# A four-layer block on one core: the windowed attention rewritten in the form of the first attention

**Profile.** One profiled execution on the slowest core, in us unless ns is written; L12 is line 12 of the kernel. 1 busy time (PEld: TensorE's weight loads), 2 busy tenths in 40 slices (PEclk: granted clock), 3 DMA queues, 4 the chain that ended last, 5 costly groups with the idle time before them and its releaser, 6 DMA issues. The chain is left out here.

```text
span 1840.5 us, 26115 instructions
## 1 busy us (share of the span) xinstructions
PE 1530.1 (83%) x9765; PEld 906.3 (49%) x9862; DVE 956.7 (52%) x1636; ACT 775.3 (42%) x1013; POOL 270.3 (15%) x274
## 2 busy tenths in 40 slices
PE   3588888887818999995888999999999995688975
PEld 3454544543707888884443535445354442233332
DVE  2465655562263434442555446564555534787874
ACT  1045445545203434331324434353443442777783
POOL 0000002000022322211211202111121001221210
PEclk8699999999658999998989999999999997798887
DMA  6233233330423553432300001010010003000000
GB/s 182 77 80 79 65 73 61 77 68 25 164 89 112 184 203 141 171 109 81 129 12 25 25 13 38 6 31 14 24 36 1 2 2 144 0 12 23 12 23 23
DMA packets 43631, 121.34 MB, mean 66 GB/s; under 512 B 6881, under 2 KB 11793, under 8 KB 39697
## 3 DMA queue, kind: packets, MB, share of 16 engines
q1 hardware_dynamic: 36098, 100.63, 18.3%
q0 software_dynamic: 5760, 18.88, 3.3%
q10 hardware_dynamic: 1680, 0.49, 0.1%
HBM read 80.24 MB, written 23.07 MB: 56 GB/s over the span
## 5 line engine op out<-in xcount | busy, mean ns | idle before, releaser
L510 DVE TENSOR_REDUCE w_neg_max<-ps 128x2 f32<-128x512 f32 x256 | 173.4, 688 | 116.8 <-PE ps L702 77.3
L610 ACT ACTIVATE w_probs<-ps 128x512 f32<-128x512 f32 (+1 forms) x256 | 131.8, 544 | 149.8 <-PE ps L722 113.7
L990 DVE TENSOR_REDUCE c_neg_max<-ps 128x4 f32<-128x1024 f32 x128 | 155.4, 1223 | 48.4 <-PE ps L1124 47.8
L1062 ACT ACTIVATE c_probs<-ps 128x1024 f32<-128x1024 f32 x128 | 124.5, 1038 | 36.6 <-PE ps L1142 36.5
L698 PE MATMUL ps<-w_kT,w_qT 99*64 99x256 bf16 x1024 | 106.2, 288 | 8.7 <-DVE w_neg_max L510 4.6
L1124 PE MATMUL ps<-c_kT,c_qT 48*128 48x256 f32 x512 | 63.5, 337 | 53.6 <-DVE c_neg_max L990 38.0
L719 PE MATMUL ps<-w_qT,w_kT 102*128 102x512 bf16 (+1 forms) x256 | 90.8, 357 | 12.6 <-DVE w_neg_max L510 5.0
L1124 PEld LDWEIGHTS ps<-c_kT,c_qT 48*128 48x128 f32 x512 | 41.4, 200 | 103.7 <-DVE c_neg_max L990 51.5
L722 PE MATMUL ps<-w_mask_k,identb 128*128 128x512 bf16 (+1 forms) x239 | 83.3, 351 | 0.0
L698 PEld LDWEIGHTS ps<-w_kT,w_qT 99*64 99x64 bf16 x1024 | 38.5, 109 | 90.3 <-issue 74.2
L702 PE MATMUL ps<-w_mask_q,identb 128*128 128x512 bf16 x197 | 78.3, 398 | 0.0
(11 more groups left out here) (296 smaller groups left out, 3224.4 us busy)
## 6 DMA issues: line engine op xcount, KB each, us to landing
m_wgu<-in_m_wgu SPq DMA_DIRECT2D x8, 1408.0 KB, 5.8
y_d<-m_y SPq DMA_DIRECT2D x8, 1280.0 KB, 6.2
c_qT<-c_q_hi SPq DMA_DIRECT2D x64, 128.0 KB, 4.3
c_w_raw<-in_f_w SPq DMA_DIRECT2D x8, 1024.0 KB, 6.8
m_w_raw<-in_f_w SPq DMA_DIRECT2D x8, 1024.0 KB, 6.7
m_wd<-in_m_wd SPq DMA_DIRECT2D x8, 768.0 KB, 7.2
c_ctxT<-in_ctxT SPq DMA_DIRECT2D x8, 512.0 KB, 3.8
c_qT<-c_q_lo SPq DMA_DIRECT2D x32, 128.0 KB, 4.6
```

Of the source, the lines that this page charges most:

```text
L510: nc.vector.tensor_reduce(neg_max[:, t, h:h + 2], bank(*j).rearrange("p (h k) -> p h k", h=2), AX.X, ALU.max, negate=True).then_inc(done[j ...
L610: nc.scalar.activation(weights(n), src, ACT.Exp).then_inc(done[jobs.slot(j)], 1)
L990: nc.vector.tensor_reduce(neg_max[:, t, :, 2 * ip:2 * ip + 2, gi], banks(*j).rearrange("p r (i k) -> p r i k", i=2), AX.X, ALU.max, negate ...
L1062: nc.scalar.activation(probs[:, n % RING, :, :], banks(*j), ACT.Exp).then_inc(done[jobs.slot(j)], 1)
```

**Timings so far.**

- three runs: 1843.67, 1843.51, 1838.81 us (median 1843.51)
- profiled execution: 1842.36 us, span 1840.5 us, mean granted clock 0.918
- TensorE busy: 1530.1 us (83%)
- VectorE busy: 956.7 us (52%)
- ScalarE busy: 775.3 us (42%)
- GpSimd busy: 270.3 us (15%)

**Task.**

```python
    x = x + jnp.tanh(g_xattn[0]) * _L0_xattn_ref(_layernorm(x, axis=-1), ctx_2048, ctx_2048, ...)
    x = x + jnp.tanh(g_ffn[0]) * _L0_ffn_ref(_layernorm(x, axis=-1), ...)
    x = x + jnp.tanh(g_xattn[1]) * _L1_xattn_ref(_layernorm(x, axis=-1), ctx_2048, L1_xattn_Wq, ...)
    x = x + jnp.tanh(g_ffn[1]) * _L1_ffn_ref(_layernorm(x, axis=-1), ...)

def _L1_xattn_ref(hidden_states, ssm_states, Wq, Wk, Wv, Wsk, Wsv, Wo):
    # HID 512, H 32 heads, HK 8 key heads, D 16, T 256, both windows 64
    q = _heads(jnp.concatenate([ssm_states, hidden_states], axis=-1) @ Wq, H)
    k, v = _heads(hidden_states @ Wk, HK), _heads(hidden_states @ Wv, HK)
    ssm_k, ssm_v = _heads(ssm_states @ Wsk, HK), _heads(ssm_states @ Wsv, HK)
    kcat = jnp.concatenate([rep(ssm_k), rep(k)], axis=2)
    vcat = jnp.concatenate([rep(ssm_v), rep(v)], axis=2)
    scores = jnp.einsum('bhqd,bhkd->bhqk', q, kcat) / np.sqrt(D) + bias   # bias: slope of the head times (key - query)
    scores = jnp.where(mask, scores, -jnp.inf)                            # 0 <= query - key < 64
    o = jnp.einsum('bhqk,bhkd->bhqd', jax.nn.softmax(scores, axis=-1), vcat)
    return o.transpose(0, 2, 1, 3).reshape(B, T, HID) @ Wo
```

**Patch.**

`attention` goes, and `window_attention` takes its place for the third layer. q and k are computed with their features on partitions (q in two halves, "q" 0 and 1; two heads' features lie on each half of the partitions), split in two F32R parts, and spread by SyncE's DMAs to the rows of qT and kT, which have 50 rows of products and slopes on each half of the partitions and two rows for the maximum. Maxima and scores come in 16 units each of 1024 columns (two PSUM banks); the two halves of the partitions are used as two row groups. The mask is added by a bfloat16 product with a 64-row selection matrix on each half. Norm is taken three rounds ahead. In `order` all sixteen maxima of the next sequence stand between the scores of this one, and behind them stand both halves of q, the maxima's transpose, the output steps, k and v.

```diff
-def attention(nc, own, sb, sem, io, ps, x, ident, identb, gates, neg_half, kept, work, windowed):
...
+def window_attention(nc, own, sb, sem, io, ps, x, ident, identb, gates, neg_half, kept, work):
+    gate = gates[:, 1:2]
+    HI, LO, PRODS = slice(0, 2 * HD), slice(2 * HD, 3 * HD), 3 * HD
+    TOP = PRODS + 2
+    ALL = TOP + 2
+    PAIRS_G, UNITS, RING, LAG = GROUPS // 2, 16, 5, 2
+    COLS = 4 * KBLK
+    QK = 2 * KT
+    QLAND = 2 * 3 * REP * 16
...
+    wq = sb("w_wq", [P, QK, PAIRS_G, P])
+    wk, wv = (sb("w_w" + n, [P, 2, KT, P]) for n in "kv")
...
+    q_hi, q_lo = (sb("w_q_" + n, [P, PAIRS_G, SEQ], F32R) for n in ("hi", "lo"))
+    k_hi, k_lo = (sb("w_k_" + n, [P, BLOCKS, 2, KBLK], F32R) for n in ("hi", "lo"))
+    v_tok = [sb(f"w_v_tok{i}", [P, BLOCKS, GROUPS, SLOT]) for i in range(2)]
+    qT = [sb(f"w_qT{i}", [P, 2, PAIRS_G, BLOCKS, P], F32R) for i in range(2)]
+    kT = [sb(f"w_kT{i}", [P, PAIRS_G, BLOCKS, P], F32R) for i in range(2)]
+    neg_max = sb("w_neg_max", [P, 2, 2, PAIRS_G, BLOCKS])
...
+    def units(numbers):
+        out = []
+        for n in numbers:
+            out.append(("s", n, 0))
+            if n % 2 and n > LAG:
+                out.append(("pv", (n - LAG) // 2, 0))
+        return out
+    maxima, outs, norm = steps("p1", range(UNITS), 1), steps("otr", range(BT), 0), steps("norm", range(3), 3)
+    order = steps("gather", [0], 3) + merge(units(range(UNITS)) + steps("pv", [UNITS // 2 - 1], 0), maxima) \
+        + norm[:1] + steps("q", [0], 2) + steps("mtr", [0], 1) + norm[1:2] + outs + norm[2:] + steps("kv", [0], 2) \
+        + steps("otr2", [0], 0) + steps("xn", [0], 3) + steps("fc", [0], 0) + steps("q", [1], 2)
+    jobs = Jobs(SLOTS, ("xn", "q", "kv", "p1", "mtr", "s", "otr", "otr2", "fc"), order, BATCH, work.count[0:SLOTS])
...
+            def step(what, n, b, par):
+                if what == "mtr":
+                    def spread(part, top):
+                        for rt in range(2):
+                            row = 64 * rt + top
+                            sp.dma_start(qT[par][row:row + 1, :, :, :, :].bitcast(F32).rearrange("p a g b n -> p (a g b) n"),
+                                         part[:, rt * P:rt * P + P].bitcast(F32)).then_inc(max_spread, 16)
+                    sp.wait_ge(max_hi_done, b + 1)
+                    spread(max_hi, TOP)
+                    sp.wait_ge(max_lo_done, b + 1)
+                    spread(max_lo, TOP + 1)
+                if what == "q":
+                    sp.wait_ge(q_lo_done, 2 * b + n + 1)
+                    cols = slice(2 * n, 2 * n + 2)
+                    for rt in range(2):
+                        for at, part in ((0, q_hi), (HD, q_hi), (2 * HD, q_lo)):
+                            at += 64 * rt
+                            for i in range(REP):
+                                row, h = 64 * rt + HD * i, i % 2 * KBLK
+                                sp.dma_start(qT[par][at:at + HD, i // 2, cols, :, h:h + KBLK].bitcast(F32).rearrange("p g b n -> p (g b) n"),
+                                             part[row:row + HD, cols, :].bitcast(F32).rearrange("p g (b n) -> p (g b) n", n=KBLK)
+                                             ).then_inc(q_spread[n], 16)
+                    if n and not (isinstance(b, int) and b == BATCH - 1):
+                        sp.dma_start(ctxT[:, :, :], io["ctxT"][bass.ds(b + 1, 1)].rearrange("o p k n -> (o p) k n")).then_inc(ctx_loaded, 16)
+                if what == "kv":
+                    sp.wait_ge(k_lo_done, b + 1)
+                    for rt in range(2):
+                        rows = slice(64 * rt, 64 * rt + 64)
+                        for at, part in ((0, k_hi), (HD, k_lo), (2 * HD, k_hi)):
+                            at += 64 * rt
+                            sp.dma_start(kT[par][at:at + HD, :, :, :].bitcast(F32).rearrange("p g b n -> p g (b n)"),
+                                         part[rows, :, :, :].bitcast(F32).rearrange("p b i n -> p (b i n)")).then_inc(k_spread, 16)
...
+                if what == "q":
+                    j = ("q", n)
+                    dve.wait_ge(q_hi_done, 2 * b + n + 1)
+                    nc.vector.scalar_tensor_tensor(out=q_lo[:, 2 * n:2 * n + 2, :].rearrange("p g n -> p (g n)"),
+                                                   in0=banks(*j)[:, 0, :], scalar=QSCALE,
+                                                   in1=q_hi[:, 2 * n:2 * n + 2, :].bitcast(F32).rearrange("p g n -> p (g n)"),
+                                                   op0=ALU.mult, op1=ALU.subtract).then_inc(q_lo_done, 1)
+                    dve.wait_ge(q_lo_done, 2 * b + n + 1)
+                    nc.vector.memset(settle[:, 1:2], 0.0).then_inc(done[jobs.slot(j)], 1)
...
+                if what == "p1":
+                    j = ("p1", n)
+                    gi, a, qb = p1_of(n)
+                    dve.wait_ge(full[jobs.slot(j)], jobs.before(b, j) + 1)
+                    nc.vector.tensor_reduce(neg_max[:, :, a, gi, qb:qb + 2],
+                                            banks(*j)[:, :, 0:2 * COLS].rearrange("p r (e k) -> p r e k", e=2),
+                                            AX.X, ALU.max, negate=True).then_inc(done[jobs.slot(j)], 1)
...
+                if what == "q":
+                    j = ("q", n)
+                    act.wait_ge(full[jobs.slot(j)], jobs.before(b, j) + 1)
+                    if isinstance(b, int) and b == 0:
+                        act.wait_ge(consts_loaded, 256)
+                    act.wait_ge(q_spread[n], b * QLAND)
+                    nc.scalar.activation(q_hi[:, 2 * n:2 * n + 2, :].rearrange("p g n -> p (g n)"), banks(*j)[:, 0, :],
+                                         ACT.Copy, scale=QSCALE).then_inc(q_hi_done, 1)
...
+                if what == "s":
+                    j = ("s", n)
+                    cols = REP * unit_of(n)[2]
+                    act.wait_ge(full[jobs.slot(j)], jobs.before(b, j) + 1)
+                    nc.scalar.activation(probs[:, n % RING, :, 0:cols], banks(*j)[:, :, 0:cols], ACT.Exp).then_inc(done[jobs.slot(j)], 1)
...
+                if what == "q":
+                    if isinstance(b, int) and b == 0:
+                        pe.wait_ge(q_loaded, 16)
+                    pe.wait_ge(ctx_loaded, b * 16 + 16)
+                    free(("q", n), outs=[("xn", 0)])
+                    for e in range(2):
+                        for k in range(QK):
+                            rhs = ctxT[:, k, :] if k < KT else xnT[par][:, k - KT, :]
+                            op = nc.tensor.matmul(banks("q", n)[:, 0, e * SEQ:e * SEQ + SEQ], wq[:, k, 2 * n + e, :],
+                                                  rhs, start=(k == 0), stop=(k == QK - 1))
+                    op.then_inc(full[jobs.slot(("q", n))], 1)
+                if what == "kv":
+                    if isinstance(b, int) and b == 0:
+                        pe.wait_ge(kv_loaded, 64)
+                    free(("kv", n))
+                    for kb in range(BLOCKS):
+                        for k in range(KT):
+                            for i, lhs in enumerate((ctxT, xnT[par])):
+                                nc.tensor.matmul(banks("kv", n)[i * KBLK:i * KBLK + KBLK, 1, kb * P:kb * P + P],
+                                                 lhs[:, k, kb * KBLK:kb * KBLK + KBLK], wv[:, i, k, :],
+                                                 start=(k == 0), stop=(k == KT - 1))
+                    for i, rhs in enumerate((ctxT, xnT[par])):
+                        for k in range(KT):
+                            op = nc.tensor.matmul(banks("kv", n)[:, 0, i * SEQ:i * SEQ + SEQ], wk[:, i, k, :], rhs[:, k, :],
+                                                  start=(k == 0), stop=(k == KT - 1))
+                    op.then_inc(full[jobs.slot(("kv", n))], 1)
+                if what == "p1":
+                    gi, a, qb = p1_of(n)
+                    if n == 0:
+                        if isinstance(b, int) and b == 0:
+                            pe.wait_ge(consts_loaded, 256)
+                            pe.wait_ge(loaded, 64)
+                        pe.wait_ge(q_spread[0], b * QLAND + QLAND)
+                        pe.wait_ge(k_spread, b * 96 + 96)
+                    if n == UNITS // 2:
+                        pe.wait_ge(q_spread[1], b * QLAND + QLAND)
+                    free(("p1", n))
+                    for e in range(2):
+                        first = max(0, qb + e - 1)
+                        for rt in range(2):
+                            rows = slice(64 * rt, 64 * rt + TOP)
+                            nc.tensor.matmul(banks("p1", n)[:, rt, e * COLS:e * COLS + COLS],
+                                             qT[par][rows, a, gi, qb + e, :], kT[par][rows, gi, first:first + 2, :],
+                                             start=(e == 0), stop=False, skip_group_check=True)
+                    for rt in range(2):
+                        rows = slice(64 * rt, 64 * rt + 64)
```

(81 more changed lines are left out.)

784 lines of the change are left out of this document (254 added, 530 removed).

**Forecast.** TensorE was taken as the bound; a round of 28 + 33.5 us plus 6 us stall and 3 us clock is 70.5 us, against 79.3. Six rounds save 53 us, the last two 7: 60 us, giving 1783 us, range 1735 to 1818.

**After the run.** The kernel now needs 3.1% less time.

The kernel takes 1785.03 us (median of four runs, 1773.89 to 1788.66) in place of 1843.59: a ratio of 0.9686, with a 95% interval of 0.9639 to 0.9732. The profiled execution took 1773.89 us, 11 us less than the median, and some 10 us of that had been won before the changed layer began: its first step stands at 854.5 us and not at 864.2. So the layer itself is compared, from that step to the first DMA of the layer behind it: 864.2 to 1531.8 us before (667.6 us), 854.5 to 1466.0 us after (611.5 us), 56 us less.

What follows compares the result with a forecast made beforehand.

Steps and rivals of the forecast that it cites:

- The bound before, and the length of its round: Second attention of the old kernel: TensorE is the bound, at full granted clock, and a full round takes about 79.3 us.
- The new round without waits: Full round after the change: sixteen maxima units at 1.75 us make 28 us, plus a 33.5 us tail, 61.5 us.
- The new wait: Ninth maxima unit waits for q's second half, spread by 24 SyncE DMAs: 20 us against 14, 6 us stall a round.
- The stall and the clock: Each new full round: 6 us of stall plus 3 us for TensorE not keeping full clock, making 70.5 us.
- the clock term: Each new full round: 3 us added because TensorE with such holes will not keep the full clock.
- The ends of the layer: Filling before the full rounds stays about as it is; the last two rounds save some 7 us.
- The six full rounds: Six full rounds of the changed layer save 6 x 8.8 = 53 us.
- The filling: Start of the changed layer, ahead of the full rounds: stays about as long as it is.
- The last two rounds: Last two rounds of the changed layer: save some 7 us.
- The way to the other side: 256-byte spreads at half speed, SyncE's queue holding up maxima and scores 12 us a round, low clock: 1865 us; slower 0.06.

**Why the prediction was right.**

**Main cause.** The windowed attention was bound by TensorE's own instructions, and the change took many of them out. Before, TensorE was busy 76.3 us of a 78.8 us round at full clock; after, 60.6 us of a 67.3 us round, in part at a lower clock. That a microsecond of TensorE's work was a microsecond of time was shown by adding some: with q's transposes done twice in the old kernel TensorE was busy 3.3 us more in a round, the round grew by 3.2 us, and the kernel took 1866.55 us in place of 1842.52. Of the 15.7 us of busy time taken out of a round 11.5 arrive; how much each removed part gave (transposes, six-product split, small units) was not parted. The new round is held up in its first half by one queue: SyncE issues 24 small DMAs for the second half of q at the start of a round, 16.4 us on average, and the ninth maxima unit waits for the last of them in most rounds, with eight units still to come; k's DMAs stand in the same queue behind the 24 of q's first half, and the first unit waits for them. With q's DMAs shared by SyncE and GpSimd the kernel took 1743.97 us, and with five of the sixteen maxima units moved to the tail 1748.69 us, against 1790.09 us for the changed kernel run again.

**The bound before, and the length of its round.** Foretold: TensorE-bound, 79.3 us a round. Measured between rounds 1 and 5 (counted from 0, the first with scores): 78.9 us. Right.

**The new round without waits.** Foretold: 16 x 1.75 = 28 us between the scores and 33.5 us of tail, 61.5 us. Measured: the tail takes 34.1 us; the last eight maxima units, which nothing holds up, take 13.7 us, 1.71 us each. Where eight units follow each other undisturbed, the pattern is two reductions of 1.23 us and two waits of 0.83 and 0.44 us, 3.73 us for two units; a little less at the edges. But up to the ninth unit a round takes 15.1 us even where neither q nor k is waited for, not 14: with q's DMAs on two queues the whole round took 63.3 us. The pieces were right within 1.1 us each, and their sum was 1.8 us too short.

**The new wait.** Foretold: 1.5 + 14.4 + 4.2 = 20 us from the round's start to the ninth unit, 6 us more than it would need. Measured: 18.1 to 19.5 us in rounds 1 to 5, 19.5 us (1112.6 to 1132.1) in round 2. The sum held although two of its parts did not: a DMA of this kind lands after 2.1 us and not 4.2 (the 4.2 us were those of DMAs four times as large), and 24 issues take 15.4 to 17.3 us and not 14.4 (0.60 us each in the median, with pauses between them and some single ones of up to 1.8 us). The wait cost less than 6 us: without it the ninth unit comes at 15.1 to 15.5 us, some 3.5 us sooner. The prediction did not see that k's DMAs stand behind q's first half in the same queue, and that TensorE waits for them too, 1.6 to 2.6 us in each of these rounds and 8.1 us in round 0. In rounds 1, 2, 4 and 5 the ninth unit then still waits 0.5 to 2.9 us for q; in round 3 it waits for a reduction only. The two ends lie so close that neither wait can be taken away alone: with k's DMAs on ScalarE's queue the ninth unit came no sooner, waited 3.73 us instead, and the kernel took 1788.69 us.

**The stall and the clock: the terms that were mis-sized.** The prediction put 6 us of stall and 3 us of low clock on top of each round, one after the other. Measured, both waits and the low clock cost 66.9 - 63.3 = 3.6 us a round together. They overlap: a low clock stretches work that stands ahead of a wait, and the wait gets shorter. In round 1, at full clock up to the ninth unit, this unit waited 2.9 us for q and came at 18.4 us. In round 2 the clock was 0.82 of full speed on average over the first 18.5 us, behind the wait for k, and a group of four products that takes 0.50 us took 0.80; the ninth unit then waited 0.7 us for q, and behind it the clock was 1.00. The low clock is not free, though. In rounds 1 and 4 it stood behind the ninth unit, and from there to the end the round took 49.1 and 49.0 us in place of 47.8: 1.3 us in two rounds of five. With k's DMAs moved it stood there in every round, and this part took 49.7 us. With both waits gone the clock was 0.99 over five rounds. The Trainium skill, page "TensorE: Matmul & The Clock Gate", section "What's actually happening", says that the throttled state is the default and that activity releases it; this trace agrees in that the low clock stands behind the waits and the full clock comes back once the units follow each other. The foretold round without the clock term, 67.5 us, is close to the 66.9 us measured, but by two errors against each other: 1.8 us too little for the work, 2.4 us too much for the wait.

**The ends of the layer: two misses that took the surplus away.** The six full rounds gave 68 us, not 53: about 12 us in each of rounds 1 to 5, and 8.1 us in round 0 (84.7 to 76.6 us), where TensorE waits 8.1 us for k. The filling was foretold to stay as it was; up to the gather step of round 0 it grew by 10.8 us (104.0 to 114.8 us), with nothing to overlap: TensorE waits 15.6 us for the first k behind q's 24 DMAs. The last two rounds were to give 7 us and gave nothing: they took about 84 us before and 85 us after, if the old kernel's round 5 was as long as the four ahead of it. 68 - 10.8 - 1 = 56 us, and the median came to 1785 us, against 1783 foretold. The mechanism and the direction were right, but that the time was right to 0.1% is luck: 15 us too little for the full rounds, 11 us not seen in the filling and 8 us in the last two rounds nearly cancel.

**The way to the other side.** That small pieces would move at half the speed, with 12 us more a round, did not happen: in the median a piece of 32 KB landed after 2.1 us. The queue did hold up maxima, but for less than the time already counted.

**What to carry to other kernels.**

When work moves from an engine to DMAs, count the DMAs: in one queue each costs its 0.6 to 0.7 us of issue, one after the other, here for pieces of 32 and of 128 KB alike, and the sum of them stands between the result and its first reader. A list of waits names who came last, not what a wait is worth: two waits on one queue can hide each other, so take them away singly and together, and look where the low clock goes when a wait moves. A stall and a low clock in the same stretch are not to be added up. And put the reader of late data as late in the round as it goes, with other work ahead of it and little behind.

**What the runs showed of the hardware.**

- GpSimd's queue issues this DMA as fast as SyncE's: 0.53 us each (0.528 to 0.60) against 0.60 us, and the two side by side cut 24 issues from 16.4 to about 8 us. The Trainium skill, page "DMA: Bandwidth & Descriptors", section "Issuing engines are not separate DMA queues", says that starting DMAs on several engines saves only the issuing time, "which is usually small relative to the DMA itself". Here it is not small: one issue is 0.6 us against 2.1 us to landing, and 24 in a row are the longest link of the round's first half. Sharing the issues was worth 46 us of the kernel, with k's earlier arrival and the full clock that came with it.
- Landing depends on the size in this range: in the median 2.1 us for the 32 KB pieces of q, 4.6 us for the 128 KB pieces of the first attention's q (both on the profile's page) and 4.8 us for k's 128 KB (3.3 to 7.6). The issue of a 32 KB and of a 128 KB piece takes SyncE the same 0.60 us.
- Where the low clock falls depends on where the wait stands. Behind a wait of 3.73 us for q the granted clock was 0.50 (the lower level, 1.2 GHz) for 3.7 us although TensorE was busy all the time; without that wait it was 1.00 there.
- ScalarE took six DMAs a round into its queue without a change of the kernel's time (1788.69 against 1790.09 us).
